# New places for the main loop's centres, products, squares, statistics, normalises, spreads and transposes

## What was changed

Only the tables change: the same operations are issued, at other places in the order of each engine. A table such as `CENTRE_AT = {t: d}` says after which tile t the operation d stands, `LATE_` marks what stands in the block after (for transposes, two blocks after), and pairs such as `INVERT_AT` are the step (d, z) on VectorE; `VARIANCE_AT` is a chunk and an add of GpSimd. The function `turn_and_gram` reads `TURN_AT` and `LATE_TURN_AT`, so of the 12 transposes of a block six instead of seven stand in the block right after it.

```diff
-CENTRE_AT = {3: 0, 6: 1, 9: 2, 12: 3, 15: 4}
-LATE_CENTRE_AT = {0: 5}
-YSQ_AT = {5: 0, 6: 1, 9: 2}
-STATS_AT = 11
-STATS_COPY_AT = 11
-VARIANCE_AT = (1, 3)
-INVERT_AT = (2, 3)
-NORMALISE_AT = {(4, 0): 0, (4, 2): 1}
-ROOT_AT = 13
-SPREAD_AT = (14, 15)
-TURN_AT = {7: 0, 8: 1, 9: 2, 12: 3, 13: 4, 16: 5, 17: 6}
-LATE_TURN_AT = {0: 7, 1: 8, 2: 9, 3: 10, 4: 11, 6: 12}
-SQUARE_AT = {3: 0, 8: 1, 13: 2, 17: 3}
-PROD_AT = {2: (0, 1, 2), 4: (3, 4), 5: (5,), 6: (6, 7), 7: (8,), 8: (9, 10), 9: (11, 12),
-           10: (13,), 11: (14,), 12: (15, 16, 17), 13: (18,), 14: (19, 20), 15: (21, 22)}
-LATE_PROD_AT = {0: (23, 24), 1: (25, 26)}
+CENTRE_AT = {5: 0, 7: 1, 10: 2, 13: 3, 16: 4}
+LATE_CENTRE_AT = {2: 5}
+YSQ_AT = {0: 0, 3: 1, 5: 2}
+STATS_AT = 7
+STATS_COPY_AT = 7
+VARIANCE_AT = (0, 7)
+INVERT_AT = (2, 0)
+NORMALISE_AT = {(3, 3): 0, (4, 0): 1}
+ROOT_AT = 14
+SPREAD_AT = (15, 17)
+TURN_AT = {7: 0, 8: 1, 10: 2, 12: 3, 13: 4, 14: 5}
+LATE_TURN_AT = {0: 6, 1: 7, 2: 8, 3: 9, 5: 10, 6: 11, 7: 12}
+SQUARE_AT = {4: 0, 10: 1, 14: 2, 16: 3}
+PROD_AT = {2: (0, 1, 2), 3: (3, 4), 6: (5, 6), 7: (7, 8), 8: (9, 10, 11, 12), 10: (13, 14, 15), 11: (16,), 12:
+           (17,), 13: (18, 19), 15: (20,), 16: (21, 22), 17: (23, 24)}
+LATE_PROD_AT = {0: (25,), 1: (26,)}
 QUAD = 32
```

## The program it belongs to

```python
x = x + L0(_gn(x), ...)        # shown below
x = x + L1(_gn(x), ...)        # per-channel 7x7 convolution with gated kernels
...
def _gn(v, G=32, eps=1e-5):    # mean and variance of 12 channels x 128 x 128
    g = v.reshape(B_, G, C_ // G, H_, W_)
    m = jnp.mean(g, axis=(2, 3, 4), keepdims=True)
    s = jnp.var(g, axis=(2, 3, 4), keepdims=True)
    return ((g - m) / jnp.sqrt(s + eps)).reshape(v.shape)
...
# L0
x_norm = _layernorm_c(x, ln1_w, ln1_b)            # over the 384 channels of a pixel
q = _dwconv3x3(_conv1x1(x_norm, wq), dwq)
k = _dwconv3x3(_conv1x1(x_norm, wk), dwk)
v = _dwconv3x3(_conv1x1(x_norm, wv), dwv)
q = q / jnp.maximum(jnp.linalg.norm(q, axis=-1, keepdims=True), EPS_NORM)
k = k / jnp.maximum(jnp.linalg.norm(k, axis=-1, keepdims=True), EPS_NORM)
attn = jnp.einsum('bndl,bnel->bnde', q, k) * scale[None]      # 8 heads of 48 channels
attn = jax.nn.softmax(attn, axis=-1)
out = jnp.einsum('bnde,bnel->bndl', attn, v)
return _layernorm_c(out, ln2_w, ln2_b)
```

## Baseline

| | before |
|---|---|
| time, median of 3 runs | 1780.02 us (1779.62 to 1786.82) |
| profiled execution: its own time, and the span of its slowest core | 1784.36 us, 1782.6 us |
| spans of the 8 cores | 1752.5 to 1782.6 us |
| busy: PE, DVE, ACT, POOL | 83%, 81%, 72%, 62% |
| chain that ended last, shares: DVE, PE, ACT, DMA, issue, POOL | 26%, 21%, 21%, 14%, 9%, 4% |
| DVE taps (L1400) in PSUM, 672 | 821.2 us busy; 163.9 us idle before them, 160.2 of it after ACT L743 |
| POOL adds (L652), 384 | 901.7 us busy; 256.6 us idle before them, 214.3 of it after ACT L758 |

### One profiled run, no edit

The page is one execution under the profiler, slowest core; times in us unless marked ns, Lnnn a source line. Parts: engine busy times, 40 slices in busy tenths (PEclk is TensorE's granted clock), DMA queues, the critical chain, the costliest instruction groups (busy, mean ns, idle before and its releaser), DMA issues.

```text
span 1782.6 us, 33048 instructions; the slowest of 8 cores (1752.5 to 1782.6 us)
## 1 busy us (share of the span) xinstructions
PE 1482.8 (83%) x13265; PEld 774.5 (43%) x13265; DVE 1449.2 (81%) x1485; ACT 1282.7 (72%) x1849; POOL 1110.7 (62%) x475
## 2 busy tenths in 40 slices
PE   0369999999998898999989999889759879847775
PEld 0244445445554454445544555445434333333332
DVE  5839877798898978988879889898938998869774
ACT  0028968798797897977979879788838766636553
POOL 2009867697697877977869769797807777640000
PEclk9569878899999999999999999999879999968887
DMA  9920110101101011011010110200078999956996
GB/s 301 324 83 21 58 48 25 60 25 48 60 25 60 25 60 48 29 56 48 38 59 25 48 58 27 60 24 25 25 200 228 261 258 263 253 135 126 184 185 132
DMA packets 119016, 179.13 MB, mean 100 GB/s; under 512 B 8400, under 2 KB 72016, under 8 KB 115536
## 3 DMA queue, kind: packets, MB, share of 16 engines
q1 hardware_dynamic: 118864, 177.03, 37.0%
HBM read 125.88 MB, written 51.12 MB: 99 GB/s over the span
## 4 chain that ended last, share of the span: by engine, by line
DVE 26%; PE 21%; ACT 21%; DMA 14%; issue 9%; POOL 4%; SPq 4%; ACTq 0%; POOLq 0%; DVEq 0%
DVE ps L1400 14%; PE ps L1052 11%; ACT arena L758 9%; DMA arena<-v_scratch 5%; DMA arena<-in_x 4%; POOL arena L652 4%; DMA x_scratch<-arena 4%; ACT arena L733 3%; DVE arena L1380 3%; ACT arena L782 2%; ACT ps L743 2%; PE ps L1308 2%; ACT arena L705 1%; SPq L550 1%; ACT arena L769 1%
## 5 line engine op out<-in xcount | busy, mean ns | idle before, releaser
L652 POOL TENSOR_TENSOR arena<-arena 128x1024 f32<-128x1024 f32 (+1 forms) x384 | 901.7, 2352 | 256.6 <-ACT arena L758 214.3
L1400 DVE SCALAR_TENSOR_TENSOR ps<-arena,dw,ps 128x1024 f32<-128x1024 f32 (+1 forms) x672 | 821.2, 1275 | 163.9 <-ACT ps L743 160.2
L1052 PE MATMUL ps<-arena 128*128 128x512 f32 x1728 | 838.0, 628 | 0.7 <-ACT arena L733 0.5
L758 ACT ACTIVATE arena<-arena,dw 128x1024 f32<-128x1024 f32 (+1 forms) x432 | 473.7, 1142 | 1.0 <-POOL arena L652 1.0
L1052 PEld LDWEIGHTS ps<-arena 128*128 128x128 f32 x1728 | 325.5, 200 | 335.6 <-issue 327.5
L733 ACT ACTIVATE arena<-ps,bias_u 128x512 f32<-128x512 f32 x288 | 197.0, 684 | 151.9 <-PE ps L1052 151.5
L1064 PEld LDWEIGHTS ps<-ident,arena 128*128 128x128 f32 x762 | 93.9, 145 | 138.6 <-issue 64.0
L1064 PE MATMUL ps<-ident,arena 128*128 128x128 f32 x762 | 120.6, 284 | 30.9 <-DVE arena L1380 19.7
L1308 PE MATMUL ps<-arena 128*26 128x128 f32 (+1 forms) x1536 | 117.4, 465 | 31.0 <-DVE arena L1646 29.8
L680 POOL TENSOR_TENSOR arena<-arena 128x1024 f32<-128x1024 f32 x32 | 76.2, 2382 | 100.7 <-ACT arena L886 56.3
L782 ACT ACTIVATE arena<-ps 128x512 f32<-128x512 f32 (+1 forms) x191 | 112.3, 590 | 28.6 <-PE ps L1064 28.4
(11 more groups left out here) (178 smaller groups left out, 1485.7 us busy)
## 6 DMA issues: line engine op xcount, KB each, us to landing
arena<-in_x SPq DMA_DIRECT2D x24, 1024.0 KB, 11.9
arena<-in_x SPq DMA_DIRECT2D x16, 1536.0 KB, 9.3
arena<-in_x SPq DMA_DIRECT2D x32, 768.0 KB, 10.9
v_scratch<-arena SPq DMA_DIRECT2D x45, 512.0 KB, 3.1
arena<-v_scratch SPq DMA_DIRECT2D x32, 576.0 KB, 12.7
arena<-x_scratch SPq DMA_DIRECT2D x95, 192.0 KB, 5.0
out<-arena SPq DMA_DIRECT2D x128, 78.0 KB
x_scratch<-arena SPq DMA_DIRECT2D x32, 256.0 KB, 8.0
```

The lines of the kernel that those rows point to most:

```text
L652: nc.gpsimd.tensor_tensor(acc, acc if z > 1 else part(e - 1), part(e), ALU.add).then_inc(pool_step, 1)
L758: A(prod[:, slot, r0 * W:r1 * W].rearrange("p (r w) -> p r w", w=W), ubuf[:, m, r0 + dy:r1 + dy, dx:dx + W], ACT.Copy, scale=dw[:, m, 3 * ...
L1052: ins = mm(ps[:, 4 + t % 2, :], wc[:, k, P * m:P * (m + 1)], xin[:, odd, k, TILE * j:TILE * (j + 1)], start=(k == 0), stop=(k == G - 1))
L1400: V.scalar_tensor_tensor(out=dst if last else acc, in0=ubuf[:, m, r0 + dy:r1 + dy, dx:dx + W], scalar=dw[:, m, 3 * dy + dx:3 * dy + dx + 1 ...
```

## Expected

No engine was full; VectorE's load was the floor, 62.5 us a block. Idle time falling from 9.9 to about 5.5 us saves 4.4 us a block, times 15 blocks 66 us: 1714 us, range 1675 to 1765.

## Measured

New time over old: 0.9421, so faster.

| | before | after |
|---|---|---|
| time, median of 4 runs | 1782.34 us (1779.62 to 1786.82) | 1678.74 us (1676.22 to 1680.26) |
| ratio after/before | | 0.9421 (95% interval 0.9399 to 0.9443) |
| profiled execution: its own time, and the span of its slowest core | 1784.36, 1782.6 us | 1676.22, 1674.4 us |
| busy: PE, DVE, ACT, POOL | 83%, 81%, 72%, 62% | 85%, 86%, 76%, 66% |

The kernel became 103.6 us faster.

The account below looks back on a forecast made before the run.

Parts of the forecast that it names:

- The main cause: Main loop: VectorE's taps idle 9.9 us a block, nearly all waiting for ScalarE's centre; this falls to about 5.5 us.
- the sum: Whole loop: 4.4 us less idle time a block, times 15 blocks, gives 66 us.
- The floor: Main loop: no operation goes away, so VectorE's load stays the floor, 62.5 us a block.
- The last centre: Centre 5: PE order puts transposes 5 and 6, tile 17 and next tile 0 behind the second normalise; about 4.8 us lost.
- The remaining idle time: Centres 4 to 5 and 5 to 0: ScalarE has about 2 us more than VectorE's taps; about 5.5 us stays.
- The risk: First square of y at tile 0 waits for the input load: ScalarE loses 6 us a block, net 2; 1810 us.

## Looking back

### Why the prediction was right, and where it was too small

**The main cause.** The kernel gained 103.6 us (ratio 0.9421, 0.9399 to 0.9443) because VectorE, whose taps and normalises are some 62.9 us of work in a block of rows both before and after, waits less for the centres that ScalarE puts into PSUM ahead of its taps. Its waits in a block shown fell from 5.07, 2.24 and 1.88 us at centres 5, 0 and 2 to 0.51 at centre 5, 1.78 at centre 0 and 0.28 at centre 3, so a block fell from 72.4 to 65.7 us. Over the run VectorE's idle time ahead of the taps fell from 163.9 to 66.4 us. Predicted were 1714 us, by this cause; measured were 1678.74, so the sum came out at 66 us where the kernel gained 103.6, and the time lies only 3.7 us above the lower end of the stated range (1675). Of the 6.6 us a block, 4.6 are at centre 5, because TensorE no longer holds back the tile ahead of that centre until the second normalise has ended.

**The floor: the wrong engine.** The prediction took VectorE as the largest load, with no engine full and a floor of 62.5 us a block. One block of after:

```profile
531.10:596.80 65.70, 64.22 (x589) 35.34 (x588) 62.90 (x55) 62.27 (x88) 57.16 (x26) 1.00 0.14 49
```

(Columns: stretch, its length, busy time and instructions of PE, PEld, DVE, ACT and POOL, granted clock, DMA share, GB/s.) DVE is busy for 62.90 of 65.70 us, as predicted, and ACT for 62.27. TensorE is the fullest by this count, with 64.22 us, and the chain of waits now runs through its tiles; it was the fullest before too, with 66.74 us against 62.97 for VectorE in a block. This the prediction did not see. It cost it nothing, since the block still stands above both.

**The last centre: right, and the larger part of the waits.** The prediction said that the second normalise held back two transposes, tile 17 and the next block's first tile on TensorE, and with them the centre behind that tile, for about 4.8 us a block. The wait there was 5.07 us and is now 0.51, which is 4.6 of the 6.6 us gained. The prediction counted only one of the two transposes as taken away; the new tables take both. With the transposes alone moved from behind the normalise, that wait fell to 0.56 us in one trial and 0.73 in another, where a block came down to 69.0 us: by itself this step gave about half of the 6.7 us. With one transpose alone put back behind the normalise in the new kernel, the wait was 3.3 to 5.0 us again and the kernel took 1725.61 instead of 1678.74 us.

**The two halves need each other: not foreseen.** The prediction took the earlier normalises and the later centres as parts of one gain and did not say that neither would gain by itself. With the layer norm and the transposes alone at their new places a block took 72.3 us as before, and the kernel 1815.45 us at a lower granted clock (0.865 to 0.895; four cores of another run at 0.904 to 0.907 had spans of 1764.5 to 1778.6 us, within those of the kernel before). With the centres, products and squares alone it took 2028.11 us. The earlier normalise needs TensorE and ScalarE to be ahead of VectorE, or it waits for its spreads (1.41 and 1.45 us); the later centres need a normalise that is out of the way, or two more tiles and transposes queue between the normalise and the centre (15.03 us of wait). The transposes can move alone: at tiles 10 to 13 the kernel took 1754.87 us (ratio 0.9845, 0.9781 to 0.991), where they delayed the statistics and 3.0 us a block came back; with two of them left to a later block, 1739.56 us in one run.

**The remaining idle time: the step that missed.** The prediction let 5.5 of 9.9 us of idle time stay, because ScalarE has some 2 us more to do than VectorE's taps take both from centre 4 to 5 and from 5 to 0. Measured were 2.6 us in the block shown: 1.78 us at centre 0, as counted, but 0.51 at centre 5 instead of 2, and 1.5 us of the 5.5 had been put to no centre at all (0.28 were found, at centre 3). The count left out the lead that a centre can have over its own first tap. VectorE's first tap behind centre 4, then ScalarE's centres 4, 5 and 0 in that block:

```profile
576.06 6.05 DVE L1400 SCALAR_TENSOR_TENSOR ps<-arena,dw,ps 128x1024 f32<-128x1024 f32 x5
```

```profile
571.20 1.11 ACT L743 ACTIVATE ps<-arena,dw 128x1024 f32<-128x1024 f32 x1
...
585.17 1.12 ACT L743 ACTIVATE ps<-arena,dw 128x1024 f32<-128x1024 f32 x1
...
596.74 1.10 ACT L743 ACTIVATE ps<-arena,dw 128x1024 f32<-128x1024 f32 x1
```

Centre 4 ended at 572.31, 3.75 us ahead of its tap, as VectorE has both normalises to do between centres 3 and 4 (4.1 us). From centre 4 to centre 5 ScalarE then took 13.98 us, 4.2 more than VectorE's eight taps (9.75 us) and not 2, but the lead took up all of that except 0.51. From centre 5 to centre 0 it took 11.55 us, 1.8 more, with no lead left, and that is the wait of 1.78. So a block gained 6.7 us instead of 4.4, and 15 blocks 100 us instead of 66. The same balance shows the other way: with centre 5 alone put back from the next block's tile 2 to its tile 0, there was no wait at centre 5 and 7.8 us at centre 0, and the kernel took 1767.36 us in its fastest run. ScalarE's work was the same; only the centre at which it had piled up was another.

**The risk: hardly any of it came.** The prediction feared that the first square of y, now at tile 0, would wait 6 us for the input load. Between 300 and 1150 us ScalarE waited for that load seven times, 4.7 us in all and 1.5 us at most. In two blocks the chain of waits does pass through the load (8.10 us at 638.92 and 8.89 at 704.84), and there the wait at centre 5 was 0.75 and 1.54 us.

**Still open.** The runs share the gain of 6.6 us out by centres (4.6 at centre 5, 1.9 at centre 2, 0.5 at centre 0, less 0.3 at centre 3) but not by tables: how much of the 1.9 us is due to the products and how much to the squares was not tried. Nor was it shown what lowered the granted clock in the kernel with only layer norm and transposes moved, where it stood at 0.81 in some blocks and 0.95 in others of the same core.

### What to carry to other kernels

In a loop of engines that each work strictly in order, the block time is the load of the fullest engine plus its waits; list those waits by the operation that ends them, and for each follow the releasing engine's order back to the operation that was itself held up. What may stand behind a late operation on a shared engine is as important as the operation's own place: one transpose behind the normalise cost some 40 us of 1679 (46.9 by the times, 37.4 by the loop). Move a consumer's place together with the lead of its producers, and count the producer's work between two hand-over points against the consumer's, less the lead that the producer already has.

### What the runs showed of the hardware

A wait of TensorE can cost more than its length, as the granted clock may fall with it. In the kernel with only centres, products and squares moved, TensorE stood still for 8.65 us until the normalise ended at 639.7, as its timeline shows:

```profile
639.71 1.12 PE L1064 MATMUL ps<-ident,arena 128*128 128x128 f32 x4 [8.65 <-DVE arena L1380]
...
642.09 4.79 PE L1052 MATMUL ps<-arena 128*128 128x512 f32 x6
...
648.01 2.84 PE L1052 MATMUL ps<-arena 128*128 128x512 f32 x6
```

The same moments in the view of stretches, with their length, the busy time and instructions of PE, PEld, DVE, ACT and POOL, the granted clock (third number from the end), DMA share and GB/s:

```profile
639.70:642.00 2.30, 2.29 (x44) 1.96 (x44) 2.30 (x3) 1.13 (x2) 0.00 (x0) 0.50 0.00 0
642.00:647.00 5.00, 5.00 (x22) 2.30 (x14) 2.53 (x3) 2.69 (x5) 3.15 (x2) 0.59 0.00 0
647.00:652.00 5.00, 5.00 (x56) 2.83 (x55) 0.00 (x0) 4.65 (x8) 4.15 (x3) 1.00 0.79 264
```

Right behind the pause the clock was 0.50, which is 1.2 of 2.4 GHz, then 0.59, and 1.00 from 647 on; the six matmuls of a tile took 4.79 us there against 2.84 us later. In the kernel with one transpose put back, a wait of 2.71 us, up to 650, was followed by this:

```profile
650.35:654.90 4.55, 4.55 (x17) 1.94 (x9) 4.55 (x5) 2.33 (x3) 4.26 (x3) 0.62 0.16 65
```

The clock was 0.62 and the tile took 4.54 us. The length of the wait alone does not decide it: the trace of that core has 13 such waits of 2.71 or 2.72 us between 300 and 1150 us, and behind seven of them the tile took 2.84 us (behind the one that ended at 580.68 the clock was 1.00), behind the other six 3.29 to 4.54 us. What tells them apart no run here shows. Nor does a fall always cost time: in the kernel before, a wait of 3.76 us for the first normalise was followed by a clock of 0.64 and a tile of 3.74 us, but TensorE then had to wait 1.34 us more for the second normalise. In the kernel after, TensorE hardly pauses in the loop, and the granted clock was 1.00 in each quarter of the stretch from 300 to 1100 us, against 0.93 to 0.97 before. The Trainium skill, in "TensorE: Matmul & The Clock Gate", section "Part 1: The HAM clock gate", says that the array's clock is gated to 1.2 GHz when the engine has been idle; the 0.50 behind the pause of 8.65 us agrees.
